# Later maxima rows: one row store moved behind the last stack loads, one transpose behind two groups of matmuls

## What was changed

SyncE issues the two DMAs that put half 0 of the maxima into the stack of batch b + 1 after the two loads of part 2 for batch b + 2, and no longer before them; the wait for those loads (`lo_sb`) now stands ahead of the rows too. TensorE transposes these maxima after `scores_by_key(b, 6)` and `context(b, 4)`, and no longer before them. ScalarE copies them out after `exponential(b, 6)`, and no longer before it. Half 1, all sizes and all other orders stay.

```diff
@@ sync, step(b) @@
                     sp.wait_ge(split_step, (b + 3) * SPLIT)
                     load_slots(sp, 1, parts[b % 2], q_ring[i], k_ring[i], stacks_in[i])
-                if real(b + 1):
-                    rows_to_stack(b + 1, 0)
-                if real(b + 2):
                     sp.wait_ge(lo_sb, b + 3)
                     load_slots(sp, 2, parts[b % 2], q_ring[i], k_ring[i], stacks_in[i])
                 if real(b + 1):
+                    rows_to_stack(b + 1, 0)
                     rows_to_stack(b + 1, 1)
@@ tensor, step(b) @@
-                maxima_by_head(b + 1, 0)
                 scores_by_key(b, 6)
                 context(b, 4)
+                maxima_by_head(b + 1, 0)
                 values_of(b + 1, 2)
                 scores_by_query(b + 1, 5)
@@ scalar, step(b) @@
+                exponential(b, 6)
                 maxima_out(b + 1, 0)
-                exponential(b, 6)
                 values_out(b + 1, 2)
```

## The program it belongs to

```python
def _L1_attn_ref(x, Wq, Wk, Wv, Wo):        # HEADS, D_K, D_V = 16, 8, 64
    q = (x @ Wq).reshape(B, T, HEADS, D_K).transpose(0, 2, 1, 3)
    k = (x @ Wk).reshape(B, T, HEADS, D_K).transpose(0, 2, 1, 3)
    v = (x @ Wv).reshape(B, T, HEADS, D_V).transpose(0, 2, 1, 3)
    scores = jnp.einsum('bhqd,bhkd->bhqk', q, k) / scale
    scores = jnp.where(causal, -jnp.inf, scores)
    attn = jax.nn.softmax(scores, axis=-1)
    ctx = jnp.einsum('bhqk,bhkd->bhqd', attn, v)
    return ctx.transpose(0, 2, 1, 3).reshape(B, T, HEADS * D_V) @ Wo

x = _layernorm(x + L0_attn(x));  x = _layernorm(x + L0_moe_ffn(x))
x = _layernorm(x + _L1_attn_ref(x, ...));  x = _layernorm(x + _L1_ffn_ref(x, ...))
```

## Where the time went without the edit

| | before |
|---|---|
| median time | 817.85 us |
| profiled execution, its own time | 819.0 us |
| its span in the trace | 817.2 us |
| PE busy | 770.2 us (94%) |
| DVE busy | 518.9 us (63%) |
| ACT busy | 464.9 us (57%) |
| GpSimd (POOL) busy | 311.1 us (38%) |
| share of PE in the chain that ended last | 62% |
| mean granted clock of TensorE | 0.982 |
| DMA queue q1 | 105088 packets, 69.85 MB, 35.2% of 16 engines' span |

### Profiler output for the unedited kernel

How to read it: one execution, slowest core, us unless ns; L and a number is a source line. 1 busy time by engine, 2 the same in 40 slices (tenths; PEclk the granted TensorE clock), 3 DMA queues, 4 the chain that set the end, 5 groups by cost and what they waited for, 6 DMA issues and landing times.

```text
span 817.2 us, 19969 instructions
## 1 busy us (share of the span) xinstructions
PE 770.2 (94%) x7472; PEld 440.3 (54%) x7472; DVE 518.9 (63%) x1400; ACT 464.9 (57%) x737; POOL 311.1 (38%) x466
## 2 busy tenths in 40 slices
PE   6899999999899997899999999999999999999992
PEld 4444444443577785355556555565555555556440
DVE  7499899995511113656866668765687655646556
ACT  3799999999222221355545445544455445464675
POOL 6134444444380005244442355433454322234505
PEclk9799999999999999999999999999999999999997
DMA  6344555443165542215542355414555224222003
GB/s 200 85 117 128 143 137 143 119 107 86 39 152 168 165 123 77 77 47 111 112 84 68 79 105 111 102 43 86 104 112 103 64 50 92 60 60 59 1 1 103
DMA packets 111739, 78.08 MB, mean 96 GB/s; under 512 B 12528, under 2 KB 103088, under 8 KB 111648
## 3 DMA queue, kind: packets, MB, share of 16 engines
q1 hardware_dynamic: 105088, 69.85, 35.2%
q0 software_dynamic: 3664, 5.70, 2.9%
q10 hardware_dynamic: 2896, 1.31, 0.6%
HBM read 37.86 MB, written 13.63 MB: 63 GB/s over the span
## 4 chain that ended last, share of the span: by engine, by line
PE 62%; DVE 3%; POOL 2%; DMA 2%; issue 1%; SPq 1%; ACT 1%; DVEq 0%; POOLq 0%
PE l_ps_c L1448 11%; PE l_ps_v L1376 8%; PE l_ps_v L1475 7%; PE l_ps_d L1461 6%; PE ex_ps_h L1067 5%; PE ex_ps_y L1086 4%; PE l_by_query L1397 4%; PE l_by_query L1388 3%; PE l_by_key L1430 2%; PE l_ps_m L1365 2%; PE l_by_key L1575 1%; PE l_ps_m L1575 1%; PE l_by_query L1565 1%; PE ex_ps_y L1093 1%; PE ex_ps_x L1075 1%
## 5 line engine op out<-in xcount | busy, mean ns | idle before, releaser
L2023 DVE TENSOR_REDUCE l_neg_max<-l_by_query 128x6 bf16<-128x768 f32 x125 | 119.6, 956 | 114.8 <-PE l_by_query L1401 114.8
L2305 POOL TENSOR_SCALAR_AFFINE_SELECT l_probs<-l_probs 128x512 f32<-128x512 f32 x128 | 86.1, 672 | 188.5 <-ACT l_probs L1728 188.3
L557 ACT ACTIVATE l_probs<-l_ps_s,minus_bound 128x1024 f32<-128x1024 f32 x128 | 138.7, 1116 | 10.3 <-PE l_ps_s L399 8.6
L1728 ACT ACTIVATE l_probs<-l_by_key 128x768 f32<-128x768 f32 x128 | 103.7, 810 | 58.1 <-PE l_by_key L1433 53.9
L1448 PE MATMUL l_ps_c<-l_probs,l_values 128*64 128x256 f32 (+1 forms) x1024 | 111.5, 339 | 0.0
L1448 PEld LDWEIGHTS l_ps_c<-l_probs,l_values 128*64 128x64 f32 x1024 | 62.1, 136 | 38.7 <-issue 19.9
L414 PE MATMUL l_ps_o<-l_probs,l_vpad 128*32 128x256 f32 x1024 | 81.9, 392 | 0.1
L1749 ACT ACTIVATE l_values<-l_ps_v 128x512 f32<-128x512 f32 x63 | 37.6, 597 | 75.3 <-PE l_ps_v L1376 73.1
L1376 PE MATMUL l_ps_v<-w_v,l_xT 128*128 128x512 f32 x126 | 71.8, 652 | 0.0
L1475 PE MATMUL l_ps_v<-w_o,l_ctx 128*128 128x128 f32 x512 | 65.8, 282 | 0.0
L2313 POOL DMA_INDIRECT l_eg<-eout_d,fetch x32 | 35.5, 1108 | 76.5 <-DMA eout_d<-y_rest 68.8
(11 more groups left out here) (303 smaller groups left out, 1442.2 us busy)
## 6 DMA issues: line engine op xcount, KB each, us to landing
l_rrep<-rden_d SPq DMA_DIRECT2D x32, 512.0 KB
q_ring<-l_parts SPq DMA_DIRECT2D x192, 64.0 KB, 2.7
k_ring<-l_parts SPq DMA_DIRECT2D x173, 64.0 KB, 2.1
w_both<-in_L_ffn_w_dram SPq DMA_DIRECT2D x32, 256.0 KB, 3.3
disp_d<-zeros SPq DMA_DIRECT2D x8, 320.0 KB, 4.1
l_xin<-in_L_attn_x_dram SPq DMA_DIRECT2D x16, 128.0 KB, 2.5
l_xr<-in_L_attn_x_dram SPq DMA_DIRECT2D x16, 128.0 KB, 2.4
x_d<-l_x SPq DMA_DIRECT2D x16, 128.0 KB, 2.1
```

Of the source, the lines that this page charges most:

```text
L557: act.activation(probs[c % RING][:, :], ps_s[c % 2][:, :], ACT.Exp, bias=k["minus_bound"][:, :], scale=SCALE).then_inc(probs_sb, 1)
L1728: act.activation(probs[c % P_RING][:, :, 0:N + P], by_key[:, :, 0:N + P], ACT.Exp, scale=SCALE).then_inc(p_sb, 1)
L2023: dve.tensor_reduce(neg_max[:, :, half, :, h].rearrange("p a u -> p u a"), query_scores(b, c)[:, :, 0:3 * P].rearrange("p u (a q) -> p u a ...
L2305: pool.affine_select(out=corners, in_=corners, compare_op=ALU.is_ge, fill=0.0, base=0, pattern=[[0, 4], [1, P]], channel_multiplier=-1).th ...
```

## Expected

The prediction took TensorE to bound the second attention, with later rows of maxima making it wait. It summed 817.85 + 6.8 of new waits - 1.5 given back = 823.2, and forecast 823 us, between 818.5 and 828.

## On the chip

The edit cost 0.69% of the run time.

The changed kernel took 823.68 us (median of 20 runs, 820.27 to 827.13), the kernel before 817.73 us (20 runs, 815.82 to 821.36). The ratio is 1.0069, 95% interval 1.0054 to 1.0084: slower by 0.7%, about 6 us.

What follows compares the result with a forecast made beforehand.

Steps and rivals of the forecast that it cites:

- The path that was named: Second attention: TensorE bounds it; moved transposes and ScalarE's copy take little off; later rows delay each batch's first product by key.
- nobody waits for part 2's loads: SyncE's loads of part 2: what they gain by their earlier issue was claimed to help nobody, so no time was counted.
- The delay of 1.38 us: SyncE's order: the rows lose the 1.38 us by which the first load of part 2 started after them before.
- The time from issue to use: Rows of maxima: 2.8 us from first issue to the product by key, taken from the one batch where TensorE waited.
- The rival: Emptier DMA queues land rows within about 1.6 us, no TensorE waits, time 816 us; chance of over 0.2% faster 0.09.
- a wait of 1.2 us: Batch with rows issued 2.98 us before its product by key: distance falls to 1.6 us, so TensorE waits 1.2 us.
- 0.94 + 1.38 = 2.3 us: Batch where TensorE already waited 0.94 us for the rows: it was to wait 1.38 us more.
- nothing in one with 4.25 us: Batch with rows issued 4.25 us before its product by key: distance falls to 2.87 us, just enough, so no wait.
- the sum of 6.8 us of new waits: TensorE's added waits for the rows over thirteen steps of the second attention, estimated at 6.8 us in all.
- The 1.5 us that TensorE should win: TensorE, transposes no longer between two short products: about 0.1 us a step given back, 1.5 us in all.
- The forecast difference: Whole kernel: 817.85 + 6.8 - 1.5 = 823.2 us; slower by over 0.2% was given a chance of 0.74.

## Looking back

### Why the prediction was right

**The main cause.** SyncE issues the rows of maxima of half 0 behind two more loads, and TensorE, which had hardly a gap in the second attention, now stands idle at the first product by key of most batches until these rows land: ten waits with 7.3 us in the profile after, one wait of 0.94 us before. The difference is 6.4 us. About 1.2 us come back over 13 steps, since a step of TensorE without a wait is 0.1 us shorter, so some 5 us are left; the measured difference is 5.95 us (823.68 - 817.73), by its interval 4.4 to 6.9 us. With SyncE's reordering alone the kernel took 823.37 us; with the reordering on TensorE and ScalarE alone it took 817.01 us, beside 818.34 us for the kernel before. So the whole loss comes from the place of two DMAs of 2 KB in SyncE's order.

**The path that was named.** The prediction said that TensorE bounds this stage, that its moved transposes and ScalarE's moved copy matter little, and that the rows' later issue is what reaches TensorE. Those two runs show each of these. It also said that nobody waits for part 2's loads, which come earlier now: TensorE's one wait for stacks in the second attention went from 1.4 to 1.3 us, and with their bytes cut to an eighth the time was still 823.27 us.

**The delay of 1.38 us.** The prediction took it from the distance between the first issue of the rows and the first load of part 2. That is how long SyncE issues the rows themselves; what goes ahead of them now is the two loads, 1.29 us in the trace after (565.94 to 567.23 us). The two are nearly the same because each is two issues of some 0.64 us, so the wrong pair gave almost the right size by luck. The time left to a batch, from issue to product without the wait, shrank by 1.2 us on average over 13 batches, by 0.4 to 1.8 us in the single ones. Adding a third issue in 14 steps, of a DMA of 1 KB that nothing reads, raised the waits from 7.3 to 13.0 us and the time from 0.69% to 1.49% over the kernel before (the second figure from four runs). The time is mostly SyncE's issuing, less the transfers'. The Trainium skill, page "DMA: Bandwidth & Descriptors", section "Rules for kernel authors", says that using further engines for DMAs brings no bandwidth and only spares issue time on the sequencer; the trace agrees that issue time is a resource of its own, since SyncE's twelve 64 KB loads stand one behind another at 0.64 us in the chain.

**The time from issue to use.** The prediction took 2.8 us from the one batch that had waited before. This term was mis-sized: in the changed kernel, in six of the ten batches that waited, the product started 2.41 to 2.49 us after the first of the two issues, in the other four 3.0 to 4.1 us. The first made the waits shorter than the prediction had them, by some 0.35 us each, the others longer, by 0.2 to 1.3 us each. That these come out nearly even in the sum is luck. With part 2's loads cut to an eighth of their bytes the same four batches took 2.38 to 2.54 us, and with the full loads but SyncE's reordering alone 2.43 to 2.97 us. So the time from issue to use varies, and how much of that is the bytes ahead of the rows, which the prediction left out, isn't settled by these runs. The rival said that with emptier queues the rows would land within 1.6 us; even with part 2's bytes nearly gone the quickest was 2.38 us, so it failed there. The same page of the Trainium skill, section "Anatomy of one DMA — SWDGE (gpsimd) path", gives a DMA a fixed cost of about 2.0 us whatever its size, most of it the receipt of the write; it speaks of DMAs issued by GpSimd, and for these 2 KB DMAs of SyncE the trace shows 1.71 us from issue to landing in the batch with the longest wait, and 3.39 us in another.

**Reserve, then loss.** The prediction compared, step by step, the time between issue and product with the time that the rows need, and let a step cost only what was missing: a wait of 1.2 us in the batch whose rows had been issued 2.98 us ahead (measured 0.88 us), 0.94 + 1.38 = 2.3 us in the batch that already waited (measured 1.80 us), nothing in one with 4.25 us (measured nothing). Other batches came out otherwise: nothing was forecast where the rows had been issued 4.27 us ahead, and 1.07 us were measured; by the same rule the batch with 3.18 us should have waited 1.0 us and waited 0.22 us. So the shape holds and the sum of 6.8 us of new waits answers to 6.4 us measured, but in part because errors in single batches cancel. The run with one of the two loads ahead of the rows shows the same shape: 819.28 us, a ratio of 1.0005 (0.9989 to 1.0022), where half of the loss would have been 3 us.

**What missed.** Besides the mis-sized time from issue to use, the prediction left out what an idle TensorE does to its clock, told below; in one profiled batch that cost another 1.6 us. It isn't needed for the measured time. The 1.5 us that TensorE should win by the better place of its transposes are in the traces, 25.11 us for a step without a wait with that part alone and 25.20 us before, some 1.2 us over 13 steps. The times alone don't resolve them: with that part alone the ratio was 0.999 (0.9967 to 1.0013). The forecast difference was 5.3 us, the measured one 5.95 us.

### What to carry to other kernels

Before moving a small DMA behind larger ones on the same engine's stream, list for each step when it is issued, when it is first used and how long it needed where somebody waited (here that varied from 2.4 to 4.1 us); what is left is a reserve, and a delay costs what exceeds it, in each turn of the loop. Count the issues ahead of it first, and their bytes second: here most took 0.64 us of SyncE whether they carried 1 KB or 64 KB, and with seven eighths of two loads' bytes gone the time stayed (823.27 us). A store on which the busiest engine's next step hangs goes ahead of loads that are wanted a batch later.

### What the runs showed of the hardware that was not expected

After the longest wait of the changed kernel, 1.80 us ending at 569.68 us, TensorE ran at half clock for a while. Busy time of the engines in stretches around it (for each stretch: length, PE, PEld, DVE, ACT, POOL, then the granted clock, DMA share and GB/s):

```profile
564.00:567.00 3.00, 3.00 (x39) 1.58 (x38) 2.03 (x3) 1.93 (x4) 1.39 (x2) 1.00 1.17 219
567.00:570.00 3.00, 1.20 (x15) 0.39 (x14) 2.21 (x4) 0.60 (x1) 0.00 (x0) 1.00 0.60 106
570.00:573.00 3.00, 3.00 (x18) 2.42 (x17) 0.00 (x0) 0.81 (x1) 0.64 (x1) 0.54 0.00 0
573.00:574.00 1.00, 1.00 (x8) 1.00 (x7) 0.00 (x0) 0.00 (x0) 0.00 (x0) 0.66 0.00 0
574.00:577.00 3.00, 3.00 (x43) 1.91 (x42) 1.13 (x2) 1.40 (x2) 0.64 (x1) 1.00 0.00 0
```

The granted clock is 1.00 up to the wait, 0.54 in the three microseconds from 570 on and 1.00 again from 574 on. The 16 matmuls of the projection in it, and the same 16 later in that step, in the timeline of the changed kernel:

```profile
571.16 3.24 PE L1473 MATMUL l_ps_v<-w_o,l_ctx 128*128 128x128 f32 x16
...
576.58 2.05 PE L1473 MATMUL l_ps_v<-w_o,l_ctx 128*128 128x128 f32 x16
```

They took 3.24 and 2.05 us. From the product by key to the rows of half 1 it was 9.60 us in this step (569.68 to 579.28) and 7.99 us in the step before it (542.61 to 550.60), so the drop cost 1.6 us on top of the wait. The run with small loads of part 2 shows the same once, after its wait of 1.90 us (9.59 us from the product to the rows of half 1). After the longest wait with SyncE's reordering alone, 1.62 us, and with one more issue, 1.70 us, it was 8.00 us both times, with no drop. In other words a stall's price can be more than its length, though it isn't after every stall. The Trainium skill, page "TensorE: Matmul & The Clock Gate", section "Part 1: The HAM clock gate", gives two states, 1.2 and 2.4 GHz, with nothing between; the trace agrees, with 0.50 in the stretches 571 to 572 and 572 to 573 us, inside the drop.

Most of SyncE's issues ahead of the rows took the same time whatever they carried; some took longer, up to 1.78 us for one load of 64 KB, and the one store of 128 KB in each step 0.34 us. The timeline of SyncE in the run with one more DMA per step, a load of 64 KB, the added DMA of 1 KB and the first one of the rows:

```profile
409.38 0.60 SPq L115 DMA_DIRECT2D k_ring<-l_parts  x1
410.02 0.60 SPq L1333 DMA_DIRECT2D l_spare<-zeros  x1
410.67 0.67 SPq L1285 DMA_DIRECT2D q_ring<-l_max_rows  x1
```
